# Mean and variance of z computed by ScalarE's accumulating passes instead of VectorE's moments, with new orders in the scan loop

**Profile.** How to read it: one execution, slowest core, us unless ns; L and a number is a source line. 1 busy time by engine, 2 the same in 40 slices (tenths; PEclk the granted TensorE clock), 3 DMA queues, 4 the chain that set the end, 5 groups by cost and what they waited for, 6 DMA issues and landing times.

```text
span 1253.5 us, 24807 instructions; the slowest of 8 cores (1248.4 to 1253.5 us)
## 1 busy us (share of the span) xinstructions
PE 1147.1 (92%) x9636; PEld 803.9 (64%) x9636; DVE 1047.5 (84%) x1644; ACT 844.6 (67%) x1812; POOL 727.3 (58%) x540
## 2 busy tenths in 40 slices
PE   5999999999898989998999999899999889989898
PEld 4435677677676766766653467677676766766665
DVE  5774588999999999997788547899999999999854
ACT  2584287878778777774448626878878777787542
POOL 0000058888898988895000001988988898989800
PEclk7899999999999999999999899999999999999999
DMA  6700000000000000000230000000000000000000
GB/s 148 165 1 1 1 2 2 2 1 1 2 2 1 1 2 1 1 9 2 69 84 1 1 1 1 2 1 2 2 1 1 1 2 1 2 1 1 1 1 9
DMA packets 20584, 16.65 MB, mean 13 GB/s; under 512 B 11536, under 2 KB 18963, under 8 KB 19795
## 3 DMA queue, kind: packets, MB, share of 16 engines
q1 hardware_dynamic: 20467, 15.07, 5.5%
HBM read 11.83 MB, written 3.20 MB: 12 GB/s over the span
## 4 chain that ended last, share of the span: by engine, by line
PE 36%; DVE 20%; POOL 17%; issue 13%; ACT 12%; DMA 1%; SPq 0%; POOLq 0%; DVEq 0%
POOL work L2198 15%; DVE work L2032 12%; ACT scan_in L1421 6%; PE ps L788 5%; PE ps L804 5%; PE ps L793 5%; PE ps L1072 4%; PE ps L672 2%; PE ps L649 2%; PE ps L684 2%; PE ps L1060 2%; DVE stats L1584 2%; POOL work L2154 1%; PE ps L1010 1%; ACT crep L1401 1%
## 5 line engine op out<-in xcount | busy, mean ns | idle before, releaser
L2198 POOL TENSOR_TENSOR work<-work,crep 128x1024 f32<-128x1024 f32 (+1 forms) x326 | 648.2, 2004 | 87.9 <-DVE work L2032 84.1
L2032 DVE TENSOR_TENSOR_SCAN work<-da,ps 128x1024 f32<-128x1024 f32 (+1 forms) x328 | 611.0, 1905 | 5.1 <-POOL carry L2207 2.0
L1421 ACT ACTIVATE scan_in<-du,bcn 128x256 f32<-128x256 f32 x1088 | 456.0, 502 | 0.0
L1072 PE MATMUL ps<-w_ident,scan_in 128*128 128x128 f32 x2304 | 351.4, 282 | 38.2 <-ACT scan_in L1421 27.3
L1072 PEld LDWEIGHTS ps<-w_ident,scan_in 128*128 128x128 f32 x2304 | 258.2, 145 | 151.7 <-ACT scan_in L1421 63.6
L2135 POOL TENSOR_TENSOR x_bc<-x_bc,bc_beta 128x64 f32<-128x64 f32 x2 | 0.6, 322 | 355.7 <-ACT x_bc L1344 355.7
L1060 PE MATMUL ps<-work,w_sel 128*32 128x256 f32 x2224 | 171.6, 390 | 8.5 <-POOL work L2198 8.3
L1312 ACT ACTIVATE work<-ps,w_gate_b 128x512 f32<-128x512 f32 x64 | 44.0, 688 | 106.3 <-PE ps L788 106.2
L1697 DVE TENSOR_REDUCE smax<-ps 128x1 f32<-128x512 f32 x128 | 79.5, 683 | 14.8 <-PE ps L649 14.5
L1084 PEld LDWEIGHTS ps<-carry,w_ident 128*128 128x128 f32 x576 | 87.0, 191 | 0.4 <-POOL carry L2181 0.4
L1270 ACT ACTIVATE da<-ps 128x512 f32<-128x512 f32 x128 | 72.8, 598 | 18.8 <-PE ps L672 16.7
(11 more groups left out here) (252 smaller groups left out, 1519.6 us busy)
## 6 DMA issues: line engine op xcount, KB each, us to landing
da<-parts_d SPq DMA_DIRECT2D x12, 192.0 KB
parts_d<-scan_in SPq DMA_DIRECT2D x8, 256.0 KB, 2.9
da<-parts_d SPq DMA_DIRECT2D x12, 144.0 KB
gate_w<-in_gate_w SPq DMA_DIRECT2D x1, 1024.0 KB, 15.1
up_w<-in_up_w SPq DMA_DIRECT2D x1, 1024.0 KB, 17.1
down_w<-in_down_w SPq DMA_DIRECT2D x1, 1024.0 KB, 19.5
da<-parts_d SPq DMA_DIRECT2D x12, 48.0 KB
x_in<-in_x SPq DMA_DIRECT2D x2, 256.0 KB, 2.8
```

What stands on the lines that cost most here:

```text
L1072: mm = eng.matmul(ps[:, bank, c:c + P], scan_in[:, m, tb, 2 * j + s].rearrange("p k c -> p (k c)"), ident[:], start=(s == 0 and tb == 0), ...
L1421: return eng.activation(scan_in[:, m, tb, :, k, :], du[:, hf, tb, :].rearrange("p (e c) -> p e c", c=GC), ACT.Copy, scale=bcn[:, hf, tb, 0 ...
L2032: eng.tensor_tensor_scan(hst[:, slot:slot + n, :].rearrange("p k t -> p (k t)"), da[:, hf, 2 * p:2 * (p + n), :].rearrange("p s t -> p (s ...
L2198: eng.tensor_tensor(prod[:, to:to + n, :].rearrange("p a (s t) -> p (a s) t", s=2).rearrange("p (r e) t -> p r e t", r=rows), hst[:, slot: ...
```

**Old kernel.**

- time, median of 3 runs: 1254.16 us (1253.39 to 1254.46)
- the profiled execution: 1255.37 us, span 1253.5 us on the slowest core
- busy: TensorE / VectorE / ScalarE / GpSimd: 1147.1 / 1047.5 / 844.6 / 727.3 us
- share of the span: 92% / 84% / 67% / 58%
- granted clock, mean of a core: 0.984 to 0.988
- costliest group of VectorE, the scans: 611.0 us
- costliest group of ScalarE, the fills of `scan_in`: 456.0 us
- costliest group of GpSimd, the products: 648.2 us

**Task.**

```python
def layer_norm(y):
    m = jnp.mean(y, -1, keepdims=True)
    v = jnp.var(y, -1, keepdims=True)
    return ln_gamma * (y - m) * jax.lax.rsqrt(v + EPS) + ln_beta

def fp_step(y_prev):
    x_tilde = (x - y_prev) @ W_mix.T + y_prev
    bc = _shift1(y_prev) @ W_bc.T
    Bt = bc_normalize(B0 + bc[..., :D_STATE])
    Ct = bc_normalize(C0 + bc[..., D_STATE:])
    y = _selective_scan(x_tilde, delta, A, Bt, Ct, D)
    return layer_norm(y)

y_star = fori_loop(0, 8, lambda i, y: y + STEP * (fp_step(y) - y), y0)
y = fp_step(y_star)
```

**Change tried.** The two moments of z leave VectorE. ScalarE passes over z once with an identity that also accumulates the sum along the channels, scales the sum to the negative mean with a small copy, passes over z again with a square (the negative mean as bias) that accumulates the sum of squares, and takes the root of that sum scaled by 1/256. VectorE keeps the reciprocal and the product of mean and reciprocal. The large output of both passes goes to `vn`, which the normalising pass overwrites later. The orders of all three engines are rearranged: `stats` is gone from VectorE's, `mean` is new in ScalarE's, and some steps have changed places.

```diff
-PE_ORDER = ("b0 b1 l0 b2 b3 l1 b4 l2 b5 z b6 k s0 b7 b8 b9 s1 v xbc b10 b11 bc x u b12 b13 b14 s2 s3 b15 c s4".split(),
-            "b0 b1 l0 b2 b3 l1 b4 l2 b5 z b6 b7 k s0 b8 b9 v xbc b10 b11 bc x u b12 b13 s1 b14 s2 s3 b15 c s4".split())
-
-DVE_ORDER = ("p0 p1 p2 p3 stats p4 norm p5 p6 p7 y p8 p9 ss p10 bcn du p11 skip p12 p13 p14 p15".split(),
-            "p0 p1 p2 p3 stats p4 norm p5 p6 y p7 p8 p9 ss p10 bcn du skip p11 p12 p13 p14 p15".split())
-
-ACT_ORDER = ("... f200 f201 f202 sum f203 f210 f211 root f212 f213 mixed f300 norm f301 ...
-            "... f200 f201 f202 sum f203 f210 f211 f212 root f213 norm mixed f300 f301 ...
+PE_ORDER = ("b0 b1 l0 b2 b3 l1 l2 b4 z b5 b6 k s0 b7 b8 b9 b10 v xbc b11 bc x u b12 b13 s1 b14 s2 s3 s4 b15 c".split(),
+            "b0 b1 l0 b2 b3 l1 b4 l2 b5 z b6 k s0 b7 b8 b9 s1 v xbc b10 b11 bc x u b12 b13 b14 s2 s3 b15 c s4".split())
+
+DVE_ORDER = ("p0 p1 p2 p3 p4 p5 norm p6 p7 y p8 p9 ss p10 bcn du p11 skip p12 p13 p14 p15".split(),
+            "p0 p1 p2 p3 p4 p5 norm p6 p7 y p8 p9 p10 ss bcn du p11 skip p12 p13 p14 p15".split())
+
+ACT_ORDER = ("... f200 f201 f202 sum f203 f210 mean f211 root f212 f213 mixed norm f300 f301 ...
+            "... f200 f201 sum f202 f203 mean f210 root f211 f212 f213 mixed f300 norm f301 ...
...
+            def back_mean(at, hf, kb):
+
+                z = halved(back_bank(at, kb))
+                eng.wait_ge(z_done.sem, z_done.count(at, kb + 1))
+                for tb in range(HB):
+                    ins = eng.activation(vn[:, tb, :], z[:, tb, :], ACT.Identity, accum_out=z_sum(at, kb)[:, tb:tb + 1])
+                ins.then_inc(zsum.sem, zsum.up(at))
+                eng.wait_ge(zsum.sem, zsum.count(at, kb + 1))
+                eng.activation(zmean[:], z_sum(at, kb), ACT.Copy, scale=-1.0 / DI
+                               ).then_inc(zmeaned.sem, zmeaned.up(at))
+
             def back_root(at, hf, kb):
 
+                z = halved(back_bank(at, kb))
+                eng.wait_ge(zmeaned.sem, zmeaned.count(at, kb + 1))
+                for tb in range(HB):
+                    ins = eng.activation(vn[:, tb, :], z[:, tb, :], ACT.Square, bias=zmean[:, tb:tb + 1],
+                                         accum_out=zsquare[:, tb:tb + 1])
+                ins.then_inc(zvar.sem, zvar.up(at))
                 eng.wait_ge(zvar.sem, zvar.count(at, kb + 1))
                 last = at.section == 2
-                eng.activation(zroot[:], z_moments(at, kb)[:, :, 1], ACT.Sqrt,
-                               bias=eps[:] if last else eps_step[:], scale=1.0 if last else STEP ** -2
+                eng.activation(zroot[:], zsquare[:], ACT.Sqrt,
+                               bias=eps[:] if last else eps_step[:], scale=(1.0 if last else STEP ** -2) / DI
                                ).then_inc(zstd.sem, zstd.up(at))
...
-            def back_stats(at, hf, kb):
-
-                eng.wait_ge(z_done.sem, z_done.count(at, kb + 1))
-                moments(at, halved(back_bank(at, kb)), zvar, HB, to=z_moments(at, kb))
-
...
-                    out=nmr[:, 0:HB], in0=z_moments(at, kb)[:, :, 0], scalar=-1.0, in1=zrstd[:],
+                    out=nmr[:, 0:HB], in0=z_sum(at, kb), scalar=-1.0 / DI, in1=zrstd[:],
                     op0=ALU.mult, op1=ALU.mult).then_inc(znmr.sem, znmr.up(at))
```

More of the change, by code:

```diff
@@ L91 @@
 GATE_Y_AT = 12
-PE_ORDER = ("b0 b1 l0 b2 b3 l1 b4 l2 b5 z b6 k s0 b7 b8 b9 s1 v xbc b10 b11 bc x u b12 b13 b14 s2 s3 b15 c s4".split(),
-            "b0 b1 l0 b2 b3 l1 b4 l2 b5 z b6 b7 k s0 b8 b9 v xbc b10 b11 bc x u b12 b13 s1 b14 s2 s3 b15 c s4".split())
-DVE_ORDER = ("p0 p1 p2 p3 stats p4 norm p5 p6 p7 y p8 p9 ss p10 bcn du p11 skip p12 p13 p14 p15".split(),
-            "p0 p1 p2 p3 stats p4 norm p5 p6 y p7 p8 p9 ss p10 bcn du skip p11 p12 p13 p14 p15".split())
-ACT_ORDER = ("f100 f101 f102 f103 f110 f111 f112 f113 f200 f201 f202 sum f203 f210 f211 root f212 f213 mixed f300 norm f301 f302 f303 f310 square f311 f312 f313 bc_root cx f000 f001 f002 f003 f010 f011 f012 f013 c".split(),
-            "f100 f101 f102 f103 f110 f111 f112 f113 f200 f201 f202 sum f203 f210 f211 f212 root f213 norm mixed f300 f301 f302 f303 f310 square f311 f312 f313 bc_root cx f000 f001 f002 f003 f010 f011 f012 f013 c".split())
+PE_ORDER = ("b0 b1 l0 b2 b3 l1 l2 b4 z b5 b6 k s0 b7 b8 b9 b10 v xbc b11 bc x u b12 b13 s1 b14 s2 s3 s4 b15 c".split(),
+            "b0 b1 l0 b2 b3 l1 b4 l2 b5 z b6 k s0 b7 b8 b9 s1 v xbc b10 b11 bc x u b12 b13 b14 s2 s3 b15 c s4".split())
+DVE_ORDER = ("p0 p1 p2 p3 p4 p5 norm p6 p7 y p8 p9 ss p10 bcn du p11 skip p12 p13 p14 p15".split(),
+            "p0 p1 p2 p3 p4 p5 norm p6 p7 y p8 p9 p10 ss bcn du p11 skip p12 p13 p14 p15".split())
+ACT_ORDER = ("f100 f101 f102 f103 f110 f111 f112 f113 f200 f201 f202 sum f203 f210 mean f211 root f212 f213 mixed norm f300 f301 f302 f303 f310 square f311 f312 f313 bc_root cx f000 f001 f002 f003 f010 f011 f012 f013 c".split(),
+            "f100 f101 f102 f103 f110 f111 f112 f113 f200 f201 sum f202 f203 mean f210 root f211 f212 f213 mixed f300 norm f301 f302 f303 f310 square f311 f312 f313 bc_root cx f000 f001 f002 f003 f010 f011 f012 f013 c".split())
 def chunks(k):
@@ L246, in hybrid_kernel @@
         zroot = sb("zroot", [P, HB])
+        zmean = sb("zmean", [P, HB])
+        zsquare = sb("zsquare", [P, HB])
         zrstd = sb("zrstd", [P, HB])
@@ L350, in hybrid_kernel @@
         stored = signal("stored", behind=1, unit=16)
-        vchain = signal("vchain", 49, 8, 20)
+        vchain = signal("vchain", 49, 6, 18)
         class Norm:
@@ L461, in hybrid_kernel @@
         zvar = signal("zvar", *back)
+        zsum = signal("zsum", *back)
+        zmeaned = signal("zmeaned", *back)
         zstd = signal("zstd", *back)
@@ L478, in back_bank, with z_sum @@
             return LAST_BANK if at.section == 2 and kb == 1 else BACK_BANK
-        def z_moments(at, kb):
+        def z_sum(at, kb):
             n = LAST_MOMENTS if at.section == 2 and kb == 1 else 7
-            return ps[:, n, 256:256 + 2 * HB].rearrange("p (b k) -> p b k", k=2)
+            return ps[:, n, 256:256 + HB]
         def halved(n):
@@ L1488, in scan_unit @@
                         back_sum(at, other, kb)
+                    elif step == "mean":
+                        back_mean(at, other, kb)
                     elif step == "root":
@@ L1562, in _ @@
                 back_sum(at, 1, 1)
+                back_mean(at, 1, 1)
                 back_root(at, 1, 1)
@@ L1997, in scan_unit @@
                     eng.memset(yT[:, :, 0:1], 0.0)
-                back = {"stats": back_stats, "norm": back_norm}
+                back = {"norm": back_norm}
                 front = {"y": back_y, "ss": front_bc, "du": front_du, "skip": front_skip, "bcn": front_norm}
@@ L2124, in _ @@
                     start_norm(coming, 1)
-                back_stats(at, 1, 1)
                 back_norm(at, 1, 1)
```

**After the run.** The edit cost 4.0% of the run time.

The changed kernel takes 1304.96 us (median; 1300.53 to 1338.53), the kernel before 1254.47 us beside it. The ratio is 1.040, with a 95% interval of 1.038 to 1.042: slower by 50 us, where 1235 us had been forecast.

What follows compares the result with a forecast made beforehand. The prediction took VectorE to bound the loop and expected about half the largest gain, 0.7 us a unit: 1254 - 22 + 3 = 1235 us, range 1213 to 1258, with chances of 0.70 faster, 0.08 within 0.2%, 0.22 slower.

Steps and rivals of the forecast that it cites:

- VectorE bounds the loop, and its relief is worth 34 to 48 us: Over 32 loop units, taking 12.1 us per eight units off VectorE wins at most 48 us, 34 if idle time only moves.
- The 3.6 us in eight units: VectorE's wait before the statistics until TensorE had made z, counted within the 12.1 us taken from VectorE in eight units.
- The unit of 21.6 us: Length of one loop unit before the change, from 216 us taken as ten units.
- ScalarE comes to 19.1 to 19.8 us, it has room: ScalarE's load per loop unit after the change, against VectorE's 20.1 us; it has room, but hardly any.
- the added time, put at 2.3 to 3 us: ScalarE's extra work per unit: four passes at 2.2 us, plus the small copy and the accumulator read-outs.
- The way to the other side: Passes at 0.75 us hold up transposes, scans wait, ScalarE sets a 22.1 us unit: 1270 us; chance of slower 0.22.
- The 3 us for the ends of the batch rows: At a batch row's two ends the back stands alone; ScalarE's longer chain costs some 1.5 us each, 3 together.
- The price of a pass: Each ScalarE pass over 128x256 taken from the normalising pass of the same shape, 558 ns; four make 2.2 us.

**Why the prediction was wrong.**

The kernel became 50 us slower (1304.96 us against 1254.47), where 19 us less had been forecast. The main cause of the measured outcome is ScalarE's added time in each unit. Four passes with their accumulator reads and a small copy, 1.8 us of busy time in each of 36 backs, stand in one serial list between the fills that TensorE waits for and the normalising that the next step of the loop waits for. With the same four passes added as spare work to the kernel before, with its orders and VectorE's moments untouched, it took 1286.7 and 1288.5 us instead of 1255.3. With the passes taken out of the changed kernel its ratio fell from 1.040 to 0.990.

What a unit is made of where TensorE's clock holds is seen on three cores, in the first batch row (us, mean of 16 units):

| | unit | VectorE busy | ScalarE busy |
|---|---|---|---|
| kernel before | 22.3 | 21.2 | 17.3 |
| changed kernel, wide passes left out | 21.9 | 20.4 | 17.8 |
| changed kernel, dummy transposes in TensorE's pauses | 22.8 | 20.5 | 19.1 |

- **"VectorE bounds the loop, and its relief is worth 34 to 48 us": mis-sized.** The change did take 24.7 us of work from VectorE, 0.7 us for each back. But with the wide passes left out and the relief kept, a unit became only 0.4 us shorter, and some 10 us came in all (1239.5 us on one core, against 1247.6 at least before). The 3.6 us in eight units in which VectorE had stood ahead of the statistics were counted as won, but even without the wide passes VectorE's idle time grew from 1.1 to 1.5 us a unit. With ScalarE's passes in place VectorE waited 8.5 us at its scans, where it had been 1.0 in the same stretch, and 2.8 us at the update of y instead of 0.7. The unit of 21.6 us, from which the sum started, was too short as well: it measured 22.3.
- **"ScalarE comes to 19.1 to 19.8 us, it has room": this is the step that failed.** The load itself was right: 19.1 us a unit (the added time, put at 2.3 to 3 us, measured 1.8). What was wrong is that a busy share below a unit's length was taken for room. Of the 1.3 us a unit by which ScalarE was busier with the wide passes than without them, 0.9 us came back as a longer unit, 29 us in 32 units. ScalarE's idle time before was room only in part. On one core, from 200 to 568 us, ScalarE stood 30.0 us until the B and C product of TensorE was there, 22.9 us until B and C were normalised, 9.9 and 9.1 us for the root's and the normalising's input. These waits belong to the loop's own chain, sum, z, root, y, B and C, fills. The last two nearly went with the change; the first two were still 32.4 and 15.6 us, and the passes fell between them, where ScalarE was working without a gap and where they delay the fills or the normalised z. When the fills were put ahead of the moments, TensorE's wait for fills fell from 27.7 to 5.7 us, and its wait for the normalised z rose from 0.5 to 21.5 us.
- **The clock was missing from the sum altogether.** Pauses of TensorE of 1.6 to 2.9 us were followed, in some units, by 11 to 14 us at 1.2 GHz, in which a unit grew from about 23 to 27 to 32 us. With dummy transposes in the pause ahead of b8 the ratio fell from 1.040 to 1.020, and a core without such a stretch took 1267.3 us against 1248.4 before. So roughly 19 us of the 50 are the longer schedule, and most of the rest the stretches; they aren't spread evenly, and a time that is that of the slowest core takes the worst of eight. The fills put ahead of the moments show it from the other side: 1330.0 us, though the units at full clock are as long as with the dummy transposes (181.1 and 180.8 us for eight of them).
- **The way to the other side** (the block holds up the transposes, so that the scans wait, at a price of 0.5 us a unit and 1270 us): its mechanism was the right one, and a unit at full clock did grow by 0.5 us. In part this was luck: it asked for 0.75 us a pass with its read, and the passes took 0.40 and 0.47 us with reads that overlap; and it said nothing of the clock. Where that holds, the time is near 1270 (1267.3 us).
- **The new orders** had been left out of the sum. Alone, with VectorE's moments, they cost 2.0% (interval 1.2 to 2.9); on one core most of it, 5.7 of 9.0 us in a batch row, lies in three units with a lowered clock. Beside ScalarE's moments no gain or loss of theirs is clear: 1.033 (1.024 to 1.042) with the old ones, 1.040 (1.038 to 1.042) with the new.
- **The 3 us for the ends of the batch rows** were too high. On the core without a half-clock stretch in its loops the time between the two loops was 230.0 us against 229.9, and that from the last sum of the last row to the end 64.8 against 63.7: 1.2 us in all.

The price of a pass had been bounded by the normalising pass, 558 ns; the passes took 400 ns (identity) and 469 (square). The Trainium skill's page "ScalarE: Activation LUTs", section "What ACT_TABLE_LOAD costs", gives 186 ns and 0.833 ns for each element of a row, and some 93 ns more for each operand that is a pointer. By it an estimate would have been 399 ns for the identity and 493 for the square; the trace agrees with the first and is 5% below the second.

The Trainium skill's page "Perfetto Trace Analysis", section "Optimizing Scalar/DVE Operations", says that with a saturated VectorE moving some work to ScalarE may make sense. The runs here show a case in which it doesn't: VectorE was at 95% of the stretch and ScalarE at 78%, and moving the work cost 4%.

What stays open: whether VectorE's relief is worth more under some other order, and whether such an order would let ScalarE's moments break even. With the moments on ScalarE and the old orders VectorE stood 30.5 us for the root in 368 us, so a good part of the relief may go there; no run here takes that wait away by itself. Why one pause is followed by a half-clock stretch and the next of the same length is not, stays open too.

**What to carry to other kernels.**

Before moving work to a less busy engine, ask what its idle time waits for. If it waits for data of the same loop that the engine itself feeds, a good part of each added microsecond delays the next round (here 0.9 of 1.3 us), and the share of busy time doesn't show how much; a cheap test is to add the work to the target engine as spare passes, with nothing taken off the other. In a loop that keeps TensorE nearly full, a new pause of one or two microseconds must be priced with the half-clock stretch that may follow it, and by the slowest of the cores; putting the work elsewhere in the same serial list moved the pause, and here brought more such stretches.

**What the runs showed of the hardware.**

- A pause of TensorE of 1.62 us, shortly before which it had been busy 15.11 of 16 us (340 to 356 us), was followed by about 11 us at a granted clock of 0.53; one of 2.58 us by 13.6 us at 0.51. In each the engine was busy all through the slow stretch, and the clock came back while it was.
- Not each such pause does it. On one core, in one batch row, four of the six pauses of 1.61 to 2.90 us were followed by such a stretch and none of the twelve of 0.95 to 1.28 us; a pause of 1.96 us in the run with dummy transposes wasn't. The same program on the same chip had these stretches in different units on different cores: core 6 had the third unit at 23.6 us, core 5 at 29.5. This spread the spans of the cores over 29 us, where they had lain within 5.
- The read of ScalarE's accumulator is an instruction of its own, 171 ns behind the identity and 203 behind the square on the mean; back to back with the next pass it hides in good part, so that two passes with their reads ended within 0.81 us (357.99 to 358.80 us, with 0.38 and 0.42 us of passes).
